# Repeating G's rows for the experts through a DRAM scratch, in place of fold products, in a fused LoRA and mixture-of-experts layer

### What is the reference?

```python
Bx = einsum('bni,bri->bnr', x, B[ids])
cond = einsum('bnr,bor->bno', Bx, A[ids])
result = einsum('bnd,od->bno', cond, W_base) + b_base
probs = softmax(einsum('bnd,ed->bne', cond, W_gate))
top_p, top_i = top_k(probs, 2); top_p = top_p / sum(top_p)
route_w = sum(one_hot(top_i) * top_p)
hw = einsum('bnd,erd->bner', cond, A_e) * route_w[..., None]
x = x + result + einsum('bner,eor->bno', hw, B_e)
```

### Which lines change?

For the first three sets, (0,0), (1,0) and (2,0), the fold products are left out. ACT, having copied G's quarter to g_sb, writes it to a DRAM scratch, waits for that, and reads it back with four DMAs that put the 16 rows of each entry on all 128 partitions of m_sb. The experts' products start the banks, and VectorE adds the banks to m_sb in place (add_g). The adds of sets (0,0) and (1,0) stand ahead of routing(0) on VectorE, that of (2,0) ahead of routing(1). The other five sets are as before.

```diff
--- before.py
+++ after.py
@@ -74,6 +74,7 @@
 
 OUT_BEFORE = [max([m for m in range(n) if OUT_BANK[m] == OUT_BANK[n]], default=None) for n in range(BATCH * CH)]
 
+ADDED = 3
 SETS = [(0, 0), (1, 0), (2, 0), (0, 1), (3, 0), (1, 1), (2, 1), (3, 1)]
 
 
@@ -149,6 +150,7 @@
         head_ps = tok_ps[:, 0:BATCH * (RANK + 2 * EXPERTS)].rearrange("p (b h) -> p b h", b=BATCH)
         hold_ps = tok_ps[:, 0:SUB * HOLD].rearrange("p (s h) -> p s h", s=SUB)
 
+        g_dram = nc.dram_tensor("g_dram", (ADDED, P, QW), F32, kind="Internal").ap()
         ids_loaded = sem("ids_loaded")
         a_loaded = sem("a_loaded")
         a_pooled = sem("a_pooled")
@@ -178,7 +180,10 @@
         head_ready = sem("head_ready")
         g_ready = sem("g_ready")
         m_done = sem("m_done")
-        m_ready = sem("m_ready")
+        g_repeated = [sem(f"g_repeated{q}") for q in range(ADDED)]
+        m_added = sem("m_added")
+        g_out = sem("g_out")
+        m_copied = sem("m_copied")
         bx_done = sem("bx_done")
         bx_ready = sem("bx_ready")
         hold_done = sem("hold_done")
@@ -346,11 +351,29 @@
                 act.wait_ge(w_used, (q + 1) * QUARTERS)
                 act.activation(g_sb[:, q, :], g_ps[q % 2][:, :], ACT.Copy).then_inc(g_ready, 1)
 
+            def send_g(q):
+                act.wait_ge(g_ready, q + 1)
+                act.dma_start(g_dram[q], g_sb[:, q, :]).then_inc(g_out, 16)
+
+            def repeat_g(q):
+
+                if q == 1:
+                    act.wait_ge(a_dve, 2)
+                    act.wait_ge(a_act, 2)
+                if q == 2:
+                    act.wait_ge(head_done, 1)
+                    act.wait_ge(tables_ready, 3)
+                act.wait_ge(g_out, 16 * (q + 1))
+                for s in range(STRIPS):
+                    rows = g_dram[q, s * QUAD:s * QUAD + RANK, :]
+                    act.dma_start(m_sb[:, 0, q, s, :], rows.unsqueeze(0).to_broadcast([EXPERTS, RANK, QW])).then_inc(
+                        g_repeated[q], 16)
+
             def copy_m(q, g):
                 n = SETS.index((q, g))
                 act.wait_ge(m_done, n + 1)
                 for s in range(STRIPS):
-                    act.activation(m_sb[:, g, q, s, :], m_bank[n][s][:, :], ACT.Copy).then_inc(m_ready, 1)
+                    act.activation(m_sb[:, g, q, s, :], m_bank[n][s][:, :], ACT.Copy).then_inc(m_copied, 1)
 
             def copy_bx(b):
                 act.wait_ge(bx_done, b + 1)
@@ -367,15 +390,18 @@
                 act.activation(zt_sb[:, b % Z_SLOTS, :], bx_ps[:, :], ACT.Copy).then_inc(zt_ready, 1)
 
             copy_g(0)
-            copy_m(0, 0)
+            send_g(0)
+            repeat_g(0)
             copy_g(1)
-            copy_m(1, 0)
+            send_g(1)
+            repeat_g(1)
             copy_bx(0)
             exp(0)
             copy_g(2)
+            send_g(2)
             copy_zt(0)
+            repeat_g(2)
             copy_bx(1)
-            copy_m(2, 0)
             exp(1)
             copy_zt(1)
             copy_bx(2)
@@ -484,6 +510,13 @@
                                       hold_ps[:, t, 0:RANK].unsqueeze(1).to_broadcast([P, EXPERTS, RANK]),
                                       route[:, t, :].unsqueeze(2).to_broadcast([P, EXPERTS, RANK]), ALU.mult).then_inc(z_ready, 1)
 
+            def add_g(q):
+                dve.wait_ge(g_repeated[q], 16 * STRIPS)
+                dve.wait_ge(m_done, q + 1)
+                for s in range(STRIPS):
+                    m = m_sb[:, 0, q, s, :]
+                    dve.tensor_tensor(m, m_bank[q][s][:, :], m, ALU.add).then_inc(m_added, 1)
+
             def finish(b, first, end):
                 for c in range(first, end):
                     n = OUT_NUMBER[b, c]
@@ -493,8 +526,11 @@
                                              op0=ALU.add, op1=ALU.add).then_inc(out_ready, 1)
 
             dve.wait_ge(tables_ready, 3)
+            add_g(0)
+            add_g(1)
             routing(0)
             finish(0, 0, 8)
+            add_g(2)
             routing(1)
             finish(0, 8, 12)
             finish(1, 0, 4)
@@ -532,9 +568,11 @@
 
             def multiply_m(q, g):
                 n = SETS.index((q, g))
-                pe.wait_ge(g_ready, q + 1)
+                added = n < ADDED
+                if not added:
+                    pe.wait_ge(g_ready, q + 1)
                 part = slice(q * QW, (q + 1) * QW)
-                for s in range(STRIPS):
+                for s in range(STRIPS if not added else 0):
                     rows = slice(s * QUAD, (s + 1) * QUAD)
                     pe.matmul(m_bank[n][s][:, :], fold_sb[rows, g, :], g_sb[rows, q, :], start=True, stop=False)
                 for s in range(STRIPS):
@@ -543,7 +581,7 @@
                         j = (i + s) % STRIPS
                         mm = pe.matmul(m_bank[n][s][j * QUAD:(j + 1) * QUAD, :],
                                        hd_sb[rows, ROUNDS * s + g, :, :].rearrange("p e r -> p (e r)"), be_sb[rows, part],
-                                       start=False, stop=True)
+                                       start=added, stop=True)
                 mm.then_inc(m_done, 1)
 
             def multiply_b(b):
@@ -577,7 +615,11 @@
                 pe.wait_ge(out_ready, OUT_NUMBER[b, c] + 1)
 
             def set_copied(q, g, strips=STRIPS):
-                pe.wait_ge(m_ready, STRIPS * SETS.index((q, g)) + strips)
+                n = SETS.index((q, g))
+                if n < ADDED:
+                    pe.wait_ge(m_added, STRIPS * n + strips)
+                else:
+                    pe.wait_ge(m_copied, STRIPS * (n - ADDED) + strips)
 
             def multiply_out(b, first, end):
                 for c in range(first, end):
```

### What does the profiler show before the change?

How to read it: one execution, slowest core, us unless ns; L and a number is a source line. 1 busy time by engine, 2 the same in 40 slices (tenths; PEclk the granted TensorE clock), 3 DMA queues, 4 the chain that set the end, 5 groups by cost and what they waited for, 6 DMA issues and landing times.

```text
span 244.7 us, 2898 instructions
## 1 busy us (share of the span) xinstructions
PE 237.8 (97%) x1117; PEld 102.9 (42%) x1117; DVE 121.0 (49%) x249; ACT 32.1 (13%) x63; POOL 22.5 (9%) x49
## 2 busy tenths in 40 slices
PE   7799999999999999999999999999999999999993
PEld 3344664432543444244343343444254354344440
DVE  0110110000428073367467197299179569659984
ACT  0300000430010310030030310400030010010000
POOL 2000300000001000101011003002001201101000
PEclk9999999999999999999999999999999999999999
DMA  5999999999999998646899999989999999954996
GB/s 207 382 416 413 417 422 418 418 422 418 418 421 422 423 346 356 236 181 273 319 323 364 374 399 386 413 313 418 333 410 319 421 417 414 422 228 171 383 391 257
DMA packets 15536, 88.57 MB, mean 362 GB/s; under 512 B 2146, under 2 KB 4322, under 8 KB 5538
## 3 DMA queue, kind: packets, MB, share of 16 engines
q1 hardware_dynamic: 10082, 58.13, 61.4%
q0 software_dynamic: 4128, 29.62, 29.0%
q10 hardware_dynamic: 1312, 0.62, 0.9%
HBM read 54.82 MB, written 33.55 MB: 361 GB/s over the span
## 4 chain that ended last, share of the span: by engine, by line
PE 94%; DMA 3%; SPq 1%; DVE 0%; issue 0%
PE out_ps L589 32%; PE g_ps L530 23%; PE g_ps L589 14%; PE bx_ps L558 12%; PE out_ps L544 3%; PE out_ps L539 3%; PE tok_ps L566 3%; DMA m_sb<-A 2%; PE tok_ps L604 2%; PE bx_ps L572 1%; PE tok_ps L613 1%; SPq L198 1%; DMA ids_sb<-ids 0%; PE g_ps L539 0%; PE g_ps L544 0%
## 5 line engine op out<-in xcount | busy, mean ns | idle before, releaser
L589 PE MATMUL out_ps<-zt_sb,m_sb 128*128 128x512 f32 x180 | 82.6, 595 | 0.0
L492 DVE SCALAR_TENSOR_TENSOR x_sb<-out_ps,bias_sb,x_sb 128x512 f32<-128x512 f32 x90 | 64.8, 746 | 26.1 <-PE out_ps L589 22.0
L530 PE MATMUL g_ps<-m_sb,a_sb 128*128 128x512 f32 x128 | 57.4, 597 | 1.2 <-DVE a_sb L204 1.2
L589 PEld LDWEIGHTS out_ps<-zt_sb,m_sb 128*128 128x128 f32 x180 | 33.6, 190 | 41.7 <-issue 38.1
L589 PE MATMUL g_ps<-zt_sb,m_sb 128*128 128x512 f32 x76 | 36.6, 598 | 0.0
L530 PEld LDWEIGHTS g_ps<-m_sb,a_sb 128*128 128x128 f32 x128 | 23.4, 190 | 29.9 <-issue 29.9
L464 DVE TENSOR_REDUCE top<-tok_ps 128x4 f32<-128x32 f32 x8 | 1.5, 191 | 56.1 <-PE tok_ps L566 56.0
L558 PE MATMUL bx_ps<-x_sb,b_sb 128*32 128x512 f32 x256 | 29.1, 595 | 0.0
L492 DVE SCALAR_TENSOR_TENSOR x_sb<-g_ps,bias_sb,x_sb 128x512 f32<-128x512 f32 x38 | 27.5, 744 | 2.4 <-PE g_ps L589 0.8
L322 POOL DMA_DIRECT2D out<-x_sb x28 | 14.9, 534 | 142.5 <-DVE x_sb L492 142.5
L589 PEld LDWEIGHTS g_ps<-zt_sb,m_sb 128*128 128x128 f32 x76 | 13.9, 190 | 15.6 <-issue 13.6
(11 more groups left out here) (57 smaller groups left out, 70.3 us busy)
## 6 DMA issues: line engine op xcount, KB each, us to landing
x_sb<-xT SPq DMA_DIRECT2D x32, 1024.0 KB, 10.0
out<-x_sb POOLq DMA_DIRECT2D x28, 1024.0 KB, 8.3
m_sb<-WT SPq DMA_DIRECT2D x16, 1024.0 KB, 13.4
out<-x_sb SPq DMA_DIRECT2D x7, 512.0 KB, 3.0
m_sb<-EgT SPq DMA_DIRECT2D x1, 1088.0 KB, 14.1
be_sb<-BeT SPq DMA_DIRECT2D x1, 1024.0 KB, 11.3
b_raw<-B SPq DMA_DIRECT2D x8, 128.0 KB, 4.5
out<-x_sb SPq DMA_DIRECT2D x2, 256.0 KB, 2.8
```

Of the source, the lines that this page charges most:

```text
L492: dve.scalar_tensor_tensor(out=x, in0=out_bank[OUT_BANK[n]][:, :], scalar=bias_sb[:, c:c + 1], in1=x, op0=ALU.add, op1=ALU.add).then_inc(o ...
L530: mm = pe.matmul(g_ps[q % 2][:, :], a_sb[:, c, :, :].rearrange("p b r -> p (b r)"), w_ring[:, s, i, :], start=(c == 0), stop=(c == CH - 1))
L589: pe.matmul(out_bank[OUT_BANK[n]][:, :], m_sb[:, b // STRIPS, c // QC, b % STRIPS, (c % QC) * P:(c % QC + 1) * P], zt_sb[:, b % Z_SLOTS, : ...
```

### How fast was the old version?

| what | value |
|---|---|
| median of 3 executions | 247.25 us (247.21 to 249.19) |
| profiled execution, its own time | 246.33 us |
| its span in the trace | 244.7 us |
| TensorE busy | 237.8 us, 97% |
| VectorE busy | 121.0 us, 49% |
| ACT busy | 32.1 us, 13% |
| chain that ended last | TensorE 94%, DMA 3% |
| fold products to out_ps, L539 | 56 matmuls, 8.0 us recorded, 640 ns of one |
| expert products, L544 | 224 matmuls, 8.1 us recorded |
| ACT's copies of M out of out_ps, L353 | 28 of 602 ns |
| DMA | 88.57 MB, mean 362 GB/s |

### Faster or slower?

Run time went up by 16.2%.

The changed kernel takes 287.54 us (287.02 to 288.78), against 247.23 us for the kernel before on the same chip: a ratio of 1.162, 95% interval 1.156 to 1.168. It is slower, as forecast, but by 40.3 us where 5.3 us was forecast, and far outside the range of 249 to 257 us.

A forecast was written before the change was run, and what follows sets the result against it. The prediction took TensorE as the bound, with the DMA engines as full. It summed 247.25 + 5.7 (W(3,0) late) - 1.1 (third set's folds) + 0.7 (its repeat and add) = 252.5 us, range 249 to 257.

The forecast's parts named there:

- TensorE and DMA are both full there: From 20 to 140 us TensorE is always busy and DMA runs 419 GB/s at share 1.02, so both count.
- the 5.7 us forecast for that tile: W(3,0), first matmul at 67.80 us, would start near 73.5, 5.7 us late, after 6.3 us of added DMA.
- a set's write and repeat cost 3.1 us of DMA: Per set, 0.26 MB written and four 0.26 MB strips read back, 1.31 MB: 3.1 us at 419 GB/s.
- The wait for routing: Routing, at 63.98 us before, follows set (1,0)'s add, ending 67 to 70; z three us later, delay not on top.
- a sign that bytes don't tell the time there: For set (1,0)'s rows, the prediction noted two trips through a queue where 8 KB took 17.3 us.
- the third set costs 0 to 3 us: Its repeat and add, ahead of routing(1), may cost 0 to 3 us, say 0.7; its folds return 1.1 us.
- The strongest way to the other side: Scratch packets slip in without delaying W and land before routing, leaving 244.0 us; faster by over 1% given 0.06.
- the folds' 3.2 us: Eight fold passes per set removed from TensorE, 1.08 us a set, 3.2 us for three sets.

### Why was the prediction right in direction and wrong in size?

**The main cause.** G's repeated rows came far too late. Of the 40.3 us lost, 37.0 us are two waits of TensorE: 17.7 us until VectorE had freed the banks of set (0,0), and 19.3 us for z, which stood behind the add of set (1,0). Both adds waited for rows that DMA took 32.6 and 31.5 us to repeat. With the transfers left out (G's unrepeated rows added from SBUF) the kernel took as long as before, a ratio of 0.9995 with an interval of 0.993 to 1.006. With the same 512 packets per set read as 128 rows in order it took 263.95 us, so what comes with reading 16 rows for each of 8 experts, outermost (half of the engines, the order in which the partitions are written, the same rows read eight times), accounts for 23.6 us of the loss; the other 17 us were still lost with the rows in order.

**Step: TensorE and DMA are both full there, so the bytes count.** Right in itself. With traffic of the same bytes put beside the unchanged kernel, nothing waiting for it, the kernel took 260.99 us; W(3,0), the weight tile with half a microsecond to spare, landed at 78.0 in place of 67.2 us. But the 5.7 us forecast for that tile are not among the 40.3 us: in the changed kernel it landed 15 us late, at 82.7, and TensorE was by then held up by the adds, until 107. So the direction came out as forecast by other waits than the weight tile's, which was the one summed up, and in that it was partly luck.

**Step: a set's write and repeat cost 3.1 us of DMA, by their bytes at 419 GB/s.** This term failed; it was the one that was mis-sized. A repeat is 512 packets of 2 KB, and how long it takes follows the turns its packets get and the engines that carry it, not its bytes at the peak rate. Three things were left out. First, its packets take turns with the 8 KB packets of W and x. With the rows in order, the second repeat's 512 packets took 13.6 us from the first to the last, and beside them ran 563 packets of 8 KB, about one for one. An estimate from the packets' own times agrees: 32 turns on each of 16 engines, of 314 and 84 ns, are 12.7 us. Second, with the experts outermost only 8 engines carry it: with the SyncE queue idle it filled 53% of 16 engines, and its packets took 7.7 us with nothing beside them. Third, in that order the packets themselves get slower: those of W and x took 393 ns in place of 314, and throughput fell from 419 to 334 GB/s at a busy share of 1.03. The second repeat's packets then took 26.6 us. With 16 rows outermost, eight DMAs to 16 partitions each, it was 502 ns and 268 GB/s, and the kernel, at 287.08 us, gained nothing. With DRAM as the destination, repeats of the same form left the others at 309 ns and 423 GB/s.

That the packets meet at the same part of SBUF is the likeliest reason: the loss appears with SBUF as the destination and goes when the rows are in the order of the other loads. The trace doesn't show it directly, and the run in order also used all 16 engines and read 128 different rows where the change reads 16 rows eight times; that re-reading alone isn't the cause is shown only by the repeats to DRAM, which read another tensor. So the cause of the slower packets stays open. The Trainium skill, "DMA: Bandwidth & Descriptors", "The descriptor swizzle", has each engine of a 128-partition transfer write one SBUF port of its own.
**Step: the wait for routing.** The path was named rightly: routing now stands behind the add of set (1,0), whose rows make two trips through ACT's queue. But the add's end was put at 67 to 70 us, and z at no further cost; the add ended at 104.2, and TensorE waited 19.3 us for z. In the kernel before, 8 KB in that queue had taken 17.3 us, a sign that bytes don't tell the time there; the prediction named it and did not carry it through to 512 packets. The second set's write to the scratch also stood behind the first set's repeat, 22.2 us where the first had taken 7.2.

**Step not taken: the banks of set (0,0).** The prediction priced only the second and the third add, and put the first at nothing without a reason. The products of set (1,0) reuse the banks that the first add has to empty, and that wait alone cost 17.7 us.

**Step: the third set costs 0 to 3 us.** In the changed kernel its add waited for TensorE and not for the rows, since the other queues were idle by then. With rows in order, where the rest was earlier, it cost 5.5 us in an execution of 269.4 us.

**The strongest way to the other side, 244.0 us from the folds' 3.2 us.** Even without any transfer it was not there. TensorE came earlier to W(3,0), waited 2.4 us and ran its first products at half clock, 5.18 us against 3.61 (in an execution of 251.14 us). Work taken off TensorE ahead of a load that just makes it was no gain here.

**What adds up.** In the two traces the span grows by 40.9 us: the two waits 37.0; a weight tile 1.0; G's first copy 1.8 us later, at 26.76 against 24.99, which the change doesn't explain (with 16 rows outermost it was at 24.21); half clock after the waits about 3.4 (1.5 in the first W(3,0) products, about 1.0 in the products after set (1,0), 0.9 in that set's own); less 3.2 for the folds. That is 40.0.

### What carries over to other kernels?

Price a DMA that runs beside a full queue by its packets: how many each engine gets, times one turn of its own packet and the other queue's, and count the engines from the outermost size. A broadcast over a few copies wants another order, or its rows prepared so that they land in the order of ordinary loads. And look for every reader of the buffers that a late add must empty: the first of them stops the engine, not the one that seems critical.

### What did the runs show of the hardware that was not expected?

- A busy share of 1.02 to 1.03 of the DMA engines went with 419, 334 or 268 GB/s. In these runs the busy share said nothing of the rate; the 8 KB packet's own time (314, 393, 502 ns) did.
- Sixteen rows outermost, meant to use twice as many engines, slowed the neighbours more than 8 experts outermost did (502 against 393 ns), and the kernel's time stayed the same. Each of its DMAs wrote 16 partitions only, so the two causes aren't told apart.
- While TensorE waited, the granted clock fell to half, and it was still at half in the next products: 32 expert products recorded 2.02 us in place of 1.16.
